# Sending a second batch of routed rows from four buffers instead of two, and sorting it later

## The diff under test

Three things change. The four copies of w1's first high parts, which ScalarE made at the end of the last full turn of cross attention, are split in two pairs, the second of them behind `take_out(it, 3)` of the closing turn; VectorE's subtractions move up accordingly. In the experts, the copy of the last logits goes ahead of the weight subtraction of tile 1, and sorting (`choose_one`) starts at tile 4 rather than tile 1 (the counting at tile 6, not 4, the loops at 16, not 12). The second segment is laid out and scattered one sequence a tile from four buffers (in tiles 14 to 25) rather than one sequence in two tiles from two buffers (tiles 12 to 35); the four buffers are shared with those that gather the outputs later, whose rows thereby are 258 elements apart.

```diff
@@ cross attention, scalar @@
                 if it.prev:
                     take_out(it, 3)
+                if it.kind == "tail":
+                    for e in range(EARLY // 2, EARLY):
+                        sh.split_w1_hi(act, e)
...
                     jobs.wait_filled(act, it, "k3")
-                    for e in range(EARLY):
+                    for e in range(EARLY // 2):
                         sh.split_w1_hi(act, e)
@@ cross attention, vector @@
                 if it.cur:
                     softmax_in(it, 0)
+                if it.kind == "tail":
+                    for e in range(EARLY // 2):
+                        sh.split_w1_lo(dve, e)
                 if it.prev:
                     take_out(it, 3)
                 if it.cur:
                     sums(it, 0)
-                if it.kind == "tail":
-                    for e in range(2):
-                        sh.split_w1_lo(dve, e)
                 if it.prev:
                     add_out(it, 0)
...
                 if it.kind == "tail":
-                    for e in range(2, EARLY):
+                    for e in range(EARLY // 2, EARLY):
                         sh.split_w1_lo(dve, e)
@@ experts @@
-        dispatch = Dispatch(nc, sh, ctx, "c", [sb(f"c_send{i}", [P, 2, W]) for i in range(2)])
-        yg = [sb(f"yg{i}", [P, 2, D]) for i in range(CS)]
+        pair_sb = [sb(f"pair{i}", [P, 2, W]) for i in range(CS)]
+        dispatch = Dispatch(nc, sh, ctx, "c", pair_sb)
+        yg = [t[:, :, 0:D] for t in pair_sb]
...
-        COUNT_AT = 4
-        LOOP_AT = 12
+        CHOOSE_AT = 4
+        COUNT_AT = 6
+        LOOP_AT = 16
...
-        send_to = LOOP_AT + 2 * (S1 - 2) - 1
-        scatter_to = LOOP_AT + 2 * S1 - 1
-        assert S1 % 2 == 0 and scatter_to + 1 < T0 - XG
+        send_to = LOOP_AT + S1 - CS - 1
+        assert S1 % CS == 0 and CS == 4 and send_to + 4 < T0 - XG
@@ experts, scalar @@
-                if it.rep == LOOP_AT - 1:
+                if it.rep == LOOP_AT - 3:
                     act.wait_ge(sort.share_done, sort.done)
                     act.wait_ge(sort.slots_done, sort.done)
+                if it.rep in (LOOP_AT - 3, LOOP_AT - 2):
                     for k in range(2):
-                        dispatch.lay_out(act, S0 + k, k, None)
-                if it.m is not None and it.rep <= send_to and it.rep % 2 == 0:
-                    k = (it.rep - LOOP_AT) // 2
-                    dispatch.lay_out(act, it.m * 2 + (S0 + 2 + k), k, it.m * 16 + 16)
+                        n = 2 * (it.rep - LOOP_AT + 3) + k
+                        dispatch.lay_out(act, S0 + n, n, None)
+                if it.m is not None and it.rep <= send_to:
+                    k = it.rep - LOOP_AT
+                    dispatch.lay_out(act, it.m * CS + (S0 + CS + k), k, it.m * 16 + 16)
@@ experts, vector @@
-                if it.rep == 1:
-                    last_logits(it)
-                    sort.choose_one(dve, 0)
-                if it.rep == 2:
-                    sort.choose_one(dve, 1)
+                if it.rep in (CHOOSE_AT, CHOOSE_AT + 1):
+                    sort.choose_one(dve, it.rep - CHOOSE_AT)
...
                 if it.rep == -1:
                     last_rows()
+                if it.rep == 1:
+                    last_logits(it)
                 if it.m is None and 0 <= it.rep < E - EARLY:
                     sh.split_w1_lo(dve, it.rep + EARLY)
@@ experts, gpsimd @@
-            for it in tiles.turns(pool, (LOOP_AT, scatter_to, 4),
-                                  (scatter_to + 1, scatter_to + (first_of_1 - scatter_to - 1) // 4 * 4, 4),
+            for it in tiles.turns(pool, (LOOP_AT, send_to, 4),
+                                  (send_to + 5, send_to + 4 + (first_of_1 - send_to - 5) // 4 * 4, 4),
...
-                if it.m is not None and it.rep <= scatter_to and it.rep % 2 == 0:
-                    k = (it.rep - LOOP_AT) // 2
-                    dispatch.scatter(pool, it.m * 2 + (k + 1), k, xs_dram[1])
-                if it.rep == scatter_to + 1:
+                if LOOP_AT - 2 <= it.rep <= send_to + 2:
+                    k = it.rep - LOOP_AT + 2
+                    dispatch.scatter(pool, it.at(1, 3 - LOOP_AT), k % CS, xs_dram[1])
+                if it.rep == send_to + 4:
                     dispatch.finish(pool, S1)
```

More of the change, by code:

```diff
@@ L1855, in take @@
                     sync.wait_ge(out_sent[u], n)
-                sync.dma_start(yg[u][:], ys_dram[0].rearrange("(k b p) d -> b p k d", k=2, p=P)[b]).then_inc(taken[u], 16)
+                sync.dma_start(yg[u], ys_dram[0].rearrange("(k b p) d -> b p k d", k=2, p=P)[b]).then_inc(taken[u], 16)
             def store_out(b, n, u):
```

## The computation

```python
def _L0_ffn_ref(x, gate_w, w1, w2):          # x: (32, 128, 256), 8 experts, top 2, hidden 512
    router_logits = jnp.einsum('bsd,de->bse', x, gate_w)
    top_logits, top_idx = jax.lax.top_k(router_logits, TOP_K)
    top_w = jax.nn.softmax(top_logits, axis=-1)
    combine = jnp.sum(jax.nn.one_hot(top_idx, N_EXPERTS, dtype=x.dtype) * top_w[..., None], axis=-2)
    h = jax.nn.silu(jnp.einsum('bsd,edf->ebsf', x, w1))
    y = jnp.einsum('ebsf,efd->ebsd', h, w2)
    out = jnp.einsum('ebsd,bse->bsd', y, combine)
    return out
...
x = x + _L0_attn_ref(_layernorm(x, axis=-1), ...)
x = x + _L0_xattn_ref(_layernorm(x, axis=-1), ctx_1024, ctx_1024, ...)
x = x + _L0_ffn_ref(_layernorm(x, axis=-1), ...)
```

## The kernel as it stood

| what | value |
|---|---|
| time, median of 3 (lowest to highest) | 1684.78 us (1684.44 to 1688.79) |
| profiled execution: its time, its span | 1686.64 us, 1684.7 us |
| TensorE busy | 1549.9 us (92%) |
| VectorE, ScalarE, GpSimd busy | 1140.3, 938.5, 823.4 us |
| first `h` matmul of tile 0, last of tile 77 | 1338.7 us, 1658.8 us |
| 1340 to 1360 us: TensorE busy, granted clock | 15.25 us, 0.83 |
| 1360 to 1380 us: TensorE busy, granted clock | 13.01 us, 0.83 |
| 1380 to 1400 us: TensorE busy, granted clock | 17.78 us, 1.00 |

### Profiler output for the unedited kernel

The page is one execution under the profiler, slowest core; times in us unless marked ns, Lnnn a source line. Parts: engine busy times, 40 slices in busy tenths (PEclk is TensorE's granted clock), DMA queues, the critical chain, the costliest instruction groups (busy, mean ns, idle before and its releaser), DMA issues. The chain is left out here.

```text
span 1684.7 us, 40119 instructions
## 1 busy us (share of the span) xinstructions
PE 1549.9 (92%) x12564; PEld 1409.6 (84%) x12565; DVE 1140.3 (68%) x2708; ACT 938.5 (56%) x2280; POOL 823.4 (49%) x760
## 2 busy tenths in 40 slices
PE   4789999999999998699999999999899678789995
PEld 3689999999999998689898989998799567678884
DVE  4877777777777875487777777778776663233453
ACT  3567777777777775354444444444466655445442
POOL 2578887888877886122222222222256543442221
PEclk7799999999999999699999999999999889999998
DMA  5111111111121120210000000000012512222554
GB/s 189 51 61 45 44 55 55 44 44 44 44 59 51 44 76 18 67 50 8 7 12 6 6 6 6 6 7 8 7 52 66 165 41 80 84 85 64 155 160 132
DMA packets 67666, 92.69 MB, mean 55 GB/s; under 512 B 7818, under 2 KB 56334, under 8 KB 67600
## 3 DMA queue, kind: packets, MB, share of 16 engines
q1 hardware_dynamic: 57904, 72.55, 14.4%
q0 software_dynamic: 6816, 16.86, 2.8%
q10 hardware_dynamic: 2880, 2.43, 0.4%
HBM read 59.67 MB, written 33.97 MB: 56 GB/s over the span
## 5 line engine op out<-in xcount | busy, mean ns | idle before, releaser
L1710 POOL TENSOR_TENSOR p<-p,rden 128x512 f32<-128x512 f32 x128 | 131.2, 1046 | 367.3 <-DVE rden L1561 367.3
L2074 DVE TENSOR_TENSOR hT_lo<-ring,hT_hi 128x512 fp32r<-128x512 f32 x78 | 53.9, 692 | 184.0 <-ACT hT_hi L1985 183.7
L1046 POOL TENSOR_TENSOR t<-t 128x384 f32<-128x384 f32 x128 | 153.2, 1207 | 46.9 <-DVE t L881 46.6
L2150 POOL DMA_INDIRECT ys_dram<-y_out,idx_at x78 | 77.1, 988 | 181.8 <-ACT y_out L1997 177.0
L633 PE MATMUL ring<-wa_lo,xT_hi 128*128 128x384 f32 (+2 forms) x320 | 125.7, 393 | 19.0 <-ACT qkT L785 13.5
L665 PEld LDWEIGHTS ring<-v,aT 128*128 128x128 f32 x1024 | 124.8, 194 | 2.1 <-DVE yT_lo L904 1.1
L665 PE MATMUL ring<-v,aT 128*128 128x65 f32 x1024 | 123.3, 274 | 1.2 <-ACT aT L764 0.9
L1446 ACT COPY pT<-ring 128x512 f32<-128x512 f32 x128 | 69.0, 591 | 96.3 <-PE ring L1338 96.1
L1052 POOL TENSOR_TENSOR f_sb<-var_y,pow_half 128x8 f32<-128x8 f32 x64 | 113.3, 1771 | 17.5 <-DVE var_y L911 17.5
L635 PE MATMUL ring<-wa_hi,xT_hi 128*128 128x384 f32 (+2 forms) x320 | 114.8, 359 | 0.0
L634 PE MATMUL ring<-wa_hi,xT_lo 128*128 128x384 f32 (+2 forms) x320 | 114.7, 359 | 0.0
(11 more groups left out here) (244 smaller groups left out, 5354.2 us busy)
## 6 DMA issues: line engine op xcount, KB each, us to landing
gate_all<-gate_dram SPq DMA_DIRECT2D x32, 512.0 KB, 4.3
in<-xs_dram SPq DMA_DIRECT2D x78, 129.0 KB, 2.2
xs_dram<-zero_row SPq DMA_DIRECT2D x26, 258.0 KB, 4.4
yg<-ys_dram SPq DMA_DIRECT2D x20, 256.0 KB, 3.0
in<-in_ctx SPq DMA_DIRECT2D x16, 256.0 KB, 2.7
w_raw<-in_w SPq DMA_DIRECT2D x8, 512.0 KB, 5.5
x_sb<-in_x SPq DMA_DIRECT2D x1, 3840.0 KB, 20.4
xs_dram<-zero_row SPq DMA_DIRECT2D x26, 129.0 KB, 4.6
```

The lines of the kernel that those rows point to most:

```text
L1046: nc.gpsimd.tensor_tensor(t1[j][:], t1[j][:], t2[j][:], ALU.add).then_inc(rope_added, 1)
L1710: nc.gpsimd.tensor_tensor(p_sb[i][:], p_sb[i][:], rden[:, i, :].rearrange("p (h o) -> p h o", o=1).to_broadcast([P, 4, P]), ALU.mult).then ...
```

## Timing with the edit

Run time went down by 1.7%.

The changed kernel takes 1658.18 us (median; 1655.52 to 1658.99) against 1684.78 us before: ratio 0.9834, 95% interval 0.9815 to 0.9853, 26.6 us less. A second measurement gave 1657.69 us against 1684.34, ratio 0.9842 (0.9821 to 0.9864). The forecast was 1663 us in a range of 1655 to 1671. The profiled execution has a span of 1657.3 us (1684.7 before).

The account below looks back on a forecast made before the run. TensorE was taken to bound the expert stage (busy 38.61 of 40 us). Gains of 1.8 (hand-over), 7.2 (first tiles) and 12.6 (sending) sum to 21.6 us, so 1663 us, 8 in 10 between 1655 and 1671.

Parts of the forecast that it names:

- The sending: Sending tiles: four buffers remove ScalarE's 3.29 us wait for the previous scatter in every second tile; 15.6 us, 12.6 counted.
- The 3 us that I gave back: Sending tiles: GpSimd's three transfers take 3.8 us against about 3.7 a tile, and double lay-outs hit two successive tiles; 3 us lost.
- The way to the slower side: Sending tiles: GpSimd becomes the limit, landing waits hit all twelve; 41 us lost against 24.6 gained, about 1701 us; slower 0.02.
- The first tiles: First expert tiles: earlier copy of the last logits, later sorting and less half clock together gain 7.2 us.
- the last logits: First tiles: their copy now precedes a 2.26 us subtraction, shortening a transposition's 3.87 us wait for a bank; 2.2 us gained.
- the sorting: First tiles: moved to tiles whose weight split is over, it mostly hides, relieving the 3.95 us hT_lo wait; 3 us gained.
- less half clock: First tiles: the half-clock matmuls after the two waits, for the bank and for hT_lo, shrink; 2 us more gained.
- this wait merely moves by two tiles: First tiles: TensorE's wait for the counts only comes two tiles later; no gain or loss put on it.
- The hand-over from cross attention: Start of the experts: two of four weight copies come later, cutting TensorE's 3.29 us idle time; about 1.8 us gained.
- little else changes: Rest of the kernel, including the combining behind: stays the same, no time put on it.

## Looking back

### Why the prediction was right, and where its terms were off

**The main cause.** The kernel became faster because laying out a row buffer no longer waits for the buffer's previous scatter to land. With two buffers ScalarE stood up to 3.3 us in ten tiles, 30.0 us in all; the activation of the next tile's h stood behind it in ScalarE's order, and TensorE behind that. The program asked for it: a buffer was to be filled again in the very tile in which GpSimd sent it, and such a scatter landed 2.4 to 3.1 us after its issue. A buffer filled at 1407.2 us was sent from 1421.5 us on and could be filled again at 1425.7. With four buffers and nothing else changed, at the old pace of one sequence in two tiles, the 25 tiles around the sending took 92.9 us instead of 110.8 to 110.9, and the kernel 1668.2 us instead of 1684.1. The denser sending that the change also makes, alone with its four buffers, gave 93.1 us and 1667.5: buffers, not pace, are what counted. Sending a buffer earlier, with two buffers only, was not tried.

**The sending was forecast at 12.6 us and is worth 17.7.** The mechanism was right: the wait for the landing was the loss, and four buffers removed it. Both numbers in the term were off. The loss was put at 15.6 us from matmul counts in two windows of 40 us (216 against 260) over ten sends; the length of the same 25 tiles before and after gives 17.8. The list of TensorE's waits gives no more than the windows did: 18.5 us before (11.6 on h, 6.9 on gT_lo) and 2.9 after, 15.6 less. The rest lies in the matmuls, which in the same 25 tiles (602 of them each time) are busy 92.44 us before and 90.02 after, though the clock is 1.00 in both:

```profile
1401.75:1512.66 110.91, 92.44 (x602) 80.22 (x600) 30.10 (x125) 55.28 (x145) 47.68 (x49) 1.00 0.28 85
1390.69:1483.79 93.10, 90.02 (x602) 79.81 (x601) 30.17 (x125) 56.69 (x148) 47.68 (x49) 1.00 0.34 101
```

The 3 us that I gave back for GpSimd's three transfers a tile and for two double lay-outs never came due. GpSimd did run without a pause, at 3.83 us a tile, but the tiles were no faster than 3.7 us, so it fell behind by a tenth of a microsecond a tile for twelve tiles, and nobody waits for a scatter of outputs until its buffer is wanted two tiles later.

**The way to the slower side** was that GpSimd becomes the limit and the landing wait falls into every sending tile, 1701 us. Half of it came true: GpSimd went from one transfer to the next with 0.30 us between them. But with four buffers no lay-out waited for a landing, so it cost nothing.

**The first tiles were forecast at 7.2 us and are worth 7.5; that the two agree is in part luck.** The forecast was 2.2 us for the last logits, 3 for the sorting and 2 for less half clock. With the last logits copied ahead of a weight subtraction, their wait went from 3.87 to 1.55 us, 2.3 for the 2.2 forecast. With the sorting moved to tiles 4 and 5, the wait of 3.95 us is gone. Behind the two waits TensorE had run partly at half clock (0.50 from 1350 to 1354 us, 0.51 from 1362 to 1366); in the changed kernel the clock is 1.00 from 1340 to 1360 us. By tile 5 the lead from all this was 12.3 us (33.5 us became 21.2 between the first and sixth transposition), and 4.7 us were given back in the next six tiles, where sorting, counts and the exponential now lie. Of these about 2 us are half clock behind the wait for the counts, 0.58 and 0.56 from 1371 to 1379 us: with the hand-over put back as it was, a trace had 1.00 there and the six tiles took 27.8 us instead of 29.9. The prediction said that this wait merely moves by two tiles; before the change the clock had stayed at 1.00 behind it. So the terms were too small by 5 us, and what was put at nothing took most of that back.

**The hand-over from cross attention was forecast at 1.8 us; its worth in the changed kernel stays open.** Two of the four weight copies that ScalarE made ahead of the turned (transposed) attention weights now come later, and TensorE's wait for these weights did shrink by 1.9 us, from 3.29 to 1.38. But from the last router matmul to the first tile's transposition the changed kernel took 26.6 us in both of its traces, against 26.1 before: the first tile's matmuls ran partly at half clock (0.57 from 1334 to 1338 us), and the gain was gone. The new hand-over alone does not decide that. With it and the old sending the first tile had the full clock and the stretch took 23.7 us; with the old hand-over it took 26.1 us in four traces at full clock and 27.6 us in a fifth, four buffers at the old pace, that met half clock. So with the clock at the same level the new hand-over is 1.0 to 2.4 us shorter, around the forecast; half clock behind it was left out of the term. With the hand-over put back, the changed kernel took 1660.2 us, 2 us more by the median and within the spread of single times, while in its one trace the stretch and the first twelve tiles were 2.2 us shorter, since that execution met no half clock there. Why the changed kernel met it in both of its traces was not settled.

**The sum.** 17.7 us for the sending and 7.5 for the first tiles, less 0.5 at the hand-over and 0.6 to 1.4 by which the last 41 tiles were slower, make 23 to 24 us; two executions with an equally quick self attention differ by 1678.3 - 1654.5 = 23.8. The forecast was 21.6: 5.1 us too little for the sending against 2.3 too much for the hand-over and about 1 us for the last tiles, where it had "little else changes". Those tiles took 148.7 to 148.8 us in the three traces in which the outputs are gathered into buffers of their own, and 149.2 to 150.2 in the five that share them with the sending; why was not tested. The medians differ by 26.6. In the first pair of traces, 27.4 us apart, 3.9 us of the lead lay ahead of everything that was changed, which leaves 23.5; that the same holds for the executions that were not traced is likely but not shown. Times of the kernel before spread from 1680.1 to 1688.8 us, those of the changed one from 1655.5 to 1659.0, and one stretch at the end of self attention alone, with identical instructions, took 44.7 us in one execution of the kernel before and 40.6 in the next. So about 3 us of the measured gain are not shown to come from the change. Whether the kernel before meets the slow form more often, and why, was not settled.

### What to carry to other kernels

An engine that fills a buffer for someone else's transfer, between two steps of a critical chain, should never find the buffer in flight: count the tiles from the filling of a buffer to the landing of its transfer, here 18 us or nearly five tiles, and have so many buffers that the next filling comes later than that, before thinning out the sends. (Only two and four were tried.) To size such a loss, subtract the lengths of equal runs of tiles; the waits listed for the bounding engine and the counts of matmuls in a window both came out 2 us short. And before crediting a change with a few microseconds, line up the two traces at the last point that the change cannot have touched: here 3.9 us of the lead in the first pair of traces was already there.

### What was not expected of the hardware

TensorE's clock after an idle gap is not always the same in two executions of one kernel. The kernel before, at 668 us, after waits of 1.0 and about 3 us, kept half clock (0.50) until about 679 us in one execution and had the full level from 672 us in another, 4 us of difference over that stretch. The Trainium skill, page "TensorE: Matmul & The Clock Gate", Part 1, says the count of slow matmuls varies between runs of the same kernel; these two traces agree, and show it in the middle of a kernel, not only at its start.

VectorE's small sorting steps sometimes take up to nine times their length. In the changed kernel one comparison of 128x96 elements took 2.10 us where its neighbour took 0.29, ending with a GpSimd subtraction that began just before it (timeline of both engines):

```profile
1356.29 2.40 POOL L2133 TENSOR_TENSOR w_first<-w_raw,w_hi 128x1024 fp32r<-128x1024 f32 x1
...
1356.71 2.10 DVE L324 TENSOR_TENSOR sort_work<-logits,top 128x96 f32<-128x96 f32 x1
1358.84 0.29 DVE L325 TENSOR_TENSOR sort_work<-sort_work,sort_rank_e 128x96 f32<-128x96 f32 x1
```

The Trainium skill, page "SBUF — State Buffer", section "Who interferes with whom", says that a VectorE instruction with two SBUF inputs contends with a GpSimd instruction that reads SBUF; the two lines agree, 1356.29 + 2.40 = 1358.69 and 1356.71 + 2.10 = 1358.81. The same happened before the change, in the sorting of tile 2, where a step that takes 0.26 us in the changed kernel took 2.38:

```profile
1359.80 2.36 POOL L2128 TENSOR_TENSOR w_first<-w_raw,w_hi 128x1024 fp32r<-128x1024 f32 x1
1359.90 2.38 DVE L327 TENSOR_TENSOR sort_hot<-sort_work,sort_first_of 128x96 f32<-128x96 f32 x1
```

So about 2 us of the 3.95 us wait there, which the prediction put down to the sorting, came from GpSimd's weight subtraction beside it. Sorting from tile 4 on did not escape it, as the 2.10 us show, but there TensorE waited only 0.18 us behind it.
